# Query parts passed from SBUF to SBUF in a gated cross-attention and feed-forward kernel

**Profile.** One profiled execution on the slowest core, in us unless ns is written; L12 is line 12 of the kernel. 1 busy time (PEld: TensorE's weight loads), 2 busy tenths in 40 slices (PEclk: granted clock), 3 DMA queues, 4 the chain that ended last, 5 costly groups with the idle time before them and its releaser, 6 DMA issues.

```text
span 598.8 us, 8013 instructions
## 1 busy us (share of the span) xinstructions
PE 551.3 (92%) x2769; PEld 388.7 (65%) x2769; DVE 318.4 (53%) x434; ACT 242.7 (41%) x434; POOL 258.7 (43%) x317
## 2 busy tenths in 40 slices
PE   3799998999979898896988999999999999999995
PEld 2785655655546454553644578888888888888883
DVE  5577876558848778385784243343423433252223
ACT  1007774447737567373464522222223222222220
POOL 7544465435736657364243042525134422543222
PEclk9799996559979889598595999999999999999998
DMA  3767777566695967659510050001400140002001
GB/s 105 182 167 220 203 209 209 144 197 172 196 261 164 260 181 211 152 145 252 122 67 36 2 176 1 0 2 70 140 0 0 53 158 0 0 35 106 0 1 72
DMA packets 32307, 69.94 MB, mean 117 GB/s; under 512 B 3985, under 2 KB 15249, under 8 KB 29713
## 3 DMA queue, kind: packets, MB, share of 16 engines
q1 hardware_dynamic: 32272, 69.49, 41.0%
HBM read 52.18 MB, written 25.43 MB: 130 GB/s over the span
## 4 chain that ended last, share of the span: by engine, by line
PE 72%; DMA 11%; POOL 4%; DVE 4%; SPq 4%; issue 2%; ACT 2%; DVEq 0%; POOLq 0%
PE gu_ps L1134 27%; PE acc_ps L1145 14%; PE t_ps L965 9%; DMA q_st<-q_parts 8%; PE s_ps L947 8%; PE o_ps L979 8%; PE tr_ps L986 2%; DMA q_parts<-qt_parts 2%; DVE negmax L652 2%; PE t_ps L1009 1%; PE tr_ps L933 1%; POOL keys L500 1%; PE gu_ps L995 1%; SPq L289 1%; ACT probs L840 1%
## 5 line engine op out<-in xcount | busy, mean ns | idle before, releaser
L652 DVE TENSOR_REDUCE negmax<-s_ps 128x4 f32<-128x1024 f32 x128 | 152.6, 1221 | 84.9 <-PE s_ps L947 83.6
L840 ACT ACTIVATE probs<-t_ps 128x512 f32<-128x512 f32 x256 | 149.0, 595 | 76.1 <-PE t_ps L965 69.6
L1134 PE MATMUL gu_ps<-xt_hi,w_sb 128*128 128x512 f32 x352 | 139.7, 397 | 0.4 <-DVE hid L768 0.4
L1134 PE MATMUL gu_ps<-xt_lo,w_sb 128*128 128x512 f32 x352 | 138.8, 394 | 0.0
L965 PE MATMUL t_ps<-q_st,keys 67*128 67x512 f32 x256 | 125.8, 508 | 1.2 <-ACT probs L840 0.9
L947 PE MATMUL s_ps<-keys,q_st 65*128 65x256 f32 x512 | 98.2, 320 | 23.6 <-DMA q_st<-q_parts 22.6
L593 POOL TENSOR_TENSOR hid_lo<-hid,hid_hi 128x512 fp32r<-128x512 f32 x44 | 56.8, 1291 | 144.7 <-ACT hid_hi L901 144.7
L947 PEld LDWEIGHTS s_ps<-keys,q_st 65*128 65x128 f32 x512 | 87.4, 220 | 35.8 <-DMA q_st<-q_parts 22.5
L763 DVE SCALAR_TENSOR_TENSOR silu<-th,gu_ps 128x512 f32<-128x512 f32 x44 | 30.3, 688 | 136.9 <-ACT th L893 136.9
L965 PEld LDWEIGHTS t_ps<-q_st,keys 67*128 67x128 f32 x256 | 54.4, 219 | 73.7 <-ACT probs L840 49.2
L979 PE MATMUL o_ps<-probs,v_aug 128*32 128x512 f32 x512 | 82.7, 724 | 0.0
(11 more groups left out here) (59 smaller groups left out, 451.7 us busy)
## 6 DMA issues: line engine op xcount, KB each, us to landing
q_st<-q_parts SPq DMA_DIRECT2D x64, 256.0 KB, 5.0
w_scratch<-weights SPq DMA_DIRECT2D x16, 528.0 KB, 5.7
w_sb<-w_scratch SPq DMA_DIRECT2D x16, 528.0 KB, 6.6
q_parts<-qt_parts SPq DMA_DIRECT2D x64, 128.0 KB
x_ring<-x SPq DMA_DIRECT2D x8, 512.0 KB, 6.1
k_raw<-ctx_t SPq DMA_DIRECT2D x32, 128.0 KB, 3.1
x_scratch<-x_ring SPq DMA_DIRECT2D x8, 512.0 KB, 4.5
c_ln<-x_scratch SPq DMA_DIRECT2D x4, 1024.0 KB, 7.1
```

What stands on the lines that cost most here:

```text
L652: dve.tensor_reduce(negmax[u % 2][:, 4 * t:4 * t + 4], s_ps[t % 2][:, :, :], AX.X, ALU.max, negate=True).then_inc(max_done, 1)
L840: act.activation(probs[:, tt, i, :], t_ps[j % 2][:, :], ACT.Exp, scale=RSCALE).then_inc(exp_done, 1)
L1134: mm = pe.matmul(gu_ps[slot][:, half, :], as_kind(w[:, k, i * P:(i + 1) * P]), as_kind(part[:, k, :]), start=(k == 0 and part is xt_hi), s ...
```

**Old kernel.**

| | before |
|---|---|
| runs | 592.86, 609.21, 608.82 us; median 608.82 us |
| profiled execution, its own time | 600.63 us |
| its span | 598.8 us |
| granted TensorE clock over the span | 0.906 |
| PE busy | 551.3 us (92%) |
| DVE, POOL, ACT busy | 318.4, 258.7, 242.7 us (53, 43, 41%) |
| DMA: packets, moved | 32307 packets, 69.94 MB |
| first matmuls of the feed-forward (L1134) in the chain of waits | at 336.84 us |

**Computes.**

```python
def attention(q, k, v):              # q = layernorm(x); k = v = ctx; B, S, E = 8, 256, 512; D = 16
    qh = q.reshape(B, S, KV, G, D).transpose(0, 2, 3, 1, 4)      # KV = 8, G = 4
    kh = k.reshape(B, S, KV, D).transpose(0, 2, 1, 3)
    vh = v.reshape(B, S, KV, D).transpose(0, 2, 1, 3)
    scores = jnp.einsum('bkgsd,bktd->bkgst', qh, kh) / math.sqrt(D)
    out = jnp.einsum('bkgst,bktd->bkgsd', jax.nn.softmax(scores, axis=-1), vh)
    return out.transpose(0, 3, 1, 2, 4).reshape(B, S, E)

def ffn(x, gate_w, up_w, down_w, gate_s, up_s, down_s):
    g = jnp.einsum('th,ih->ti', x, gate_w) * gate_s
    u = jnp.einsum('th,ih->ti', x, up_w) * up_s
    return jnp.einsum('ti,hi->th', jax.nn.silu(g) * u, down_w) * down_s

x = x + jnp.tanh(g_xattn[0]) * attention(layernorm(x), ctx_512, ctx_512)
x = x + jnp.tanh(g_ffn[0]) * ffn(layernorm(x), ...)
```

**Patch.** The scratch `q_parts` and the functions `store_q` and `load_q` go. `pass_q` sends one unit's rows from `qt_parts` straight to its tile, in four transfers (two parts, two copies) of 128 rows of 1 KB. So that 16 neighbouring partitions of `q_st` receive 16 depths of 8 heads, the rows of x are written in the order (depth, head) when they are normalised. What waited for the store now waits for the arrival of a unit (`q_in`, 64 instead of 32 counts). The first load of `c_ln`, its moments and its normalisation, which lie over attention buffers, stand one step later.

```diff
-    q_parts = nc.dram_tensor("q_parts", [B, UNITS, D, 2, UH, S], F32).ap()
-            def store_q(b, c):
+            def pass_q(u):
+                b, k = divmod(u, UNITS)
+                c, j = divmod(k, 2)
                 sp.wait_ge(qt_lo_done, 2 * b + c + 1)
-                for j in range(2):
-                    for part in range(2):
-                        sp.dma_start(q_parts[b, 2 * c + j, :, part, :, :].rearrange("d h s -> h d s"),
-                                     qt_parts[c][:, part, j, :].bitcast(F32)).then_inc(qt_stored[2 * c + j], 16)
-            def load_q(u):
-                b, k = divmod(u, UNITS)
-                sp.wait_ge(qt_stored[k], 32 * (b + 1))
                 if u >= QSLOTS:
                     waited(sp, sp_passed)
                     sp.wait_ge(t_done, 2 * PAIRS * (u - QSLOTS + 1))
                 waited(sp, sp_passed)
-                src = q_parts[b, k].rearrange("d part h s -> (d part) h s")
-                for r in range(2):
-                    sp.dma_start(q_st[u % QSLOTS][r * 2 * D:(r + 1) * 2 * D, :, :].bitcast(F32), src).then_inc(q_in[u % QSLOTS], 16)
+                for part in range(2):
+                    rows = qt_parts[c][:, part, j, :].bitcast(F32)
+                    for r in range(2):
+                        at = r * 2 * D + part
+                        sp.dma_start(q_st[u % QSLOTS][at:at + 2 * D - 1:2, :, :].bitcast(F32),
+                                     rows).then_inc(q_in[u % QSLOTS], 16)
...
                 if first and k == 0:
                     place_maxima(1)
-                    store_q(1, 1)
                 if u + 4 < ALL:
-                    load_q(u + 4)
+                    pass_q(u + 4)
                 if u + 2 < ALL:
                     place_maxima(u + 2)
-                if k == 0 and not first and not last:
-                    store_q(b + 1, 1)
...
-                if b is NORMS and k == 1:
-                    for q in range(UNITS):
-                        sp.wait_ge(qt_stored[q], 32 * B)
+                if b is NORMS and k == 2:
+                    for v in (ALL - 4, ALL - 3):
+                        sp.wait_ge(q_in[v % QSLOTS], 64 * (v // QSLOTS + 1))
                         waited(sp, sp_passed)
                     sp.dma_start(c_ln[:, :, :], x1c_view[0]).then_inc(c_in, 16)
...
-                if k == 3 and norming:
-                    store_q(b + 2, 0)
...
+            def by_depth(row):
+                return row.rearrange("p (k d h) -> p k h d", k=UNITS, d=D)
+            def by_head(row):
+                return row.rearrange("p (k h d) -> p k h d", k=UNITS, d=D)
...
-                    pool.tensor_scalar(dst[:, t, :], src[:, t, :], rstd[:, t:t + 1], shift[:, t:t + 1],
+                    pool.tensor_scalar(to(dst[:, t, :]), of(src[:, t, :]), rstd[:, t:t + 1], shift[:, t:t + 1],
                                        ALU.mult, ALU.add).then_inc(done, 1)
...
                 pool.wait_ge(qt_copied, 2 * b + c + 1)
                 if reused:
-                    pool.wait_ge(qt_stored[2 * c], 32 * b)
-                    pool.wait_ge(qt_stored[2 * c + 1], 32 * b)
+                    for v in range(UNITS * (b - 1) + 2 * c, UNITS * (b - 1) + 2 * c + 2):
+                        pool.wait_ge(q_in[v % QSLOTS], 64 * (v // QSLOTS + 1))
...
-                    if b == LAST and k == 0:
+                    if b == LAST and k == 1:
                         norm_chunk(0, False)
```

More of the change, by code:

```diff
@@ L194, in build @@
         qt_lo_done = sem("qt_lo_done")
-        qt_stored = [sem(f"qt_stored{k}") for k in range(UNITS)]
         q_in = [sem(f"q_in{k}") for k in range(QSLOTS)]
@@ L328, in _ @@
             load_x(1)
-            store_q(0, 0)
             for k in range(2):
-                load_q(k)
-            store_q(0, 1)
-            load_q(2)
+                pass_q(k)
+            pass_q(2)
             load_v(0)
-            load_q(3)
+            pass_q(3)
             sp.wait_ge(x_normed, 2 * ST)
             load_x(2)
-            store_q(1, 0)
             place_maxima(0)
@@ L443, in _, with norm_tiles @@
                 pool.memset(tile[ZROW:DROWS, :, :].bitcast(F32), 1.0).then_inc(filled, 1)
-            def norm_tiles(rows, n, src, dst, tiles, done):
+            def by_depth(row):
+                return row.rearrange("p (k d h) -> p k h d", k=UNITS, d=D)
+            def by_head(row):
+                return row.rearrange("p (k h d) -> p k h d", k=UNITS, d=D)
+            def norm_tiles(rows, n, src, dst, tiles, done, to=lambda row: row, of=lambda row: row):
                 pool.wait_ge(moments_done, tiles)
@@ L465, in norm_batch @@
                     pool.wait_ge(qt_turned, 2 * b)
-                norm_tiles(b, ST, x_ring[b % XSLOTS], x_norm, ST * (b + 1), x_normed)
+                norm_tiles(b, ST, x_ring[b % XSLOTS], x_norm, ST * (b + 1), x_normed, by_depth, by_head)
             def queries_high(b, c, reused):
@@ L587, in norm_chunk @@
                     pool.wait_ge(qt_turned, 2 * B)
+                    for v in (ALL - 2, ALL - 1):
+                        pool.wait_ge(q_in[v % QSLOTS], 64 * (v // QSLOTS + 1))
                 norm_tiles(B + c, CT, c_ln, c_norm, ST * B + CT * (c + 1), c_normed)
@@ L796, in _ @@
                     step(b, k, False, b == LAST)
-                    if b is NORMS and k >= 2:
-                        for t in range(2 * k - 4, 2 * k - 2):
+                    if (b, k) in ((NORMS, 3), (LAST, 0)):
+                        for t in range(2 * (b - NORMS), 2 * (b - NORMS) + 2):
                             chunk_moments(0, t)
@@ L874, in step @@
                 if last and k == 2:
-                    for q in range(UNITS):
-                        act.wait_ge(qt_stored[q], 32 * B)
+                    for v in range(ALL - UNITS, ALL):
+                        act.wait_ge(q_in[v % QSLOTS], 64 * (v // QSLOTS + 1))
                     rows_high(0, 0, 1)
@@ L940, in scores @@
                 if t == 0:
-                    pe.wait_ge(q_in[u % QSLOTS], 32 * (u // QSLOTS + 1))
+                    pe.wait_ge(q_in[u % QSLOTS], 64 * (u // QSLOTS + 1))
                     pe.wait_ge(keys_done, 2 * b + h + 1)
```

**After the run.** The kernel now needs 8.0% less time.

| | before | after |
|---|---|---|
| runs of the first comparison | 592.86 to 609.21, median 602.51 us (4) | 546.64 to 547.57, median 547.23 us (4) |
| median of those within 1.5% of the fastest | 594.5 us (2) | 547.23 us (4) |
| profiled execution, its own time | 600.63 us | 546.95 us |
| its span | 598.8 us | 545.0 us |
| granted TensorE clock over the span | 0.906 | 0.987 |

The ratio of after to before is 0.9203, with a 95% interval of 0.9157 to 0.925. The fall is 47 us by the second row of the table and 54 us between the two profiled executions, from which the stretches and waits are read. The whole gain lies in the attention: it reaches the feed-forward 53.5 us earlier, of a difference of 53.8 us between the spans.

A forecast was written before the change was run, and what follows sets the result against it. The prediction took the attention stages to be bound by TensorE, which also stood still for query tiles. Its sum was 608.8 - 15 (waits) - 18 (clock) + 2 (costs) = 578 us, between 558 and 600 us.

The forecast's parts named there:

- The starting point, 608.8 us: Whole kernel before the change: the time of 608.8 us from which the forecast's terms were taken off.
- TensorE waits for query tiles, for two transfers in series and for a store ahead of the load: Attention: scores wait 22.6 us in ten places; store then load in series, and a store delays the next unit's load.
- About 15 of the 22.6 us of waits go: Attention scores: with the store gone and rows sent at first need, about 15 us of query-tile waits vanish.
- Part of it at the start: Start of the kernel: first hop of 3.1 us and its issue saved, less two more issues, within the 15 us.
- 18 us of clock come back: Attention, 60 to 120 and 240 to 300 us: half to two thirds of low-clock stretches go, returning 18 us.
- Costs of 2 us: 2 us added: short-row transfers may land later; feed-forward's first normalisation, one unit later on GpSimd, put at 0 to 3.
- The danger, four transfers of short rows landing 3 us later: In each of 32 units, transfers land 3 us or more later, clock stays low: about 628 us; chance of slower 0.10.

**Why the time fell by 8%, and by more than predicted.**

The main cause is measured: TensorE no longer waits for query tiles, and with these waits the half clock that followed them has gone. The waits were 22.6 us in the profiled execution before (600.6 us) and are 0.3 us in that after (546.95 us); between the first shifted product and the feed-forward the granted clock was 0.83 over 293 us and is 0.99 over 239 us. The clock is the larger part. For the same 1445 or so matmuls of that stretch TensorE was busy 268.2 us and is busy 224.7 us, 43.5 us less; it stood idle 24.8 us and now 14.3 us, 10.5 us less. (The ends of matmuls are modelled, so the split is good to a few us.) That the second follows from the first was tested: with five waits of together 23.6 us, for transfers that nobody else needs, put into the changed kernel it took 601.0 us instead of 547.2, and its clock over the same part was 0.83 again.

Why the tiles were late was tested with stores that nobody reads, put back into the changed kernel. At their old places in SyncE's order it took 571.0 us; with only the store of each batch's second half moved one step later, behind the next unit's pass, 549.7 us; with the passes then held until their stores had landed, 562.6 us; with all stores at the ends of later steps 548.8 us. So in the changed kernel a store ahead of the next unit's transfer in the same queue costs 21 to 26 us, a store that must land first 13 us, and the 8.4 MB 2 to 4 us, which the spread of the runs could also make.

Point by point, the terms of the forecast against what was measured:

- *The starting point, 608.8 us.* Too high. It was the median of three runs between 592.9 and 609.2 us; the waits and clocks to be taken off it were read in an execution of 600.6 us. These 8 us are in the miss of 31 us.
- *TensorE waits for query tiles, for two transfers in series and for a store ahead of the load.* Right, both parts measured. The store in the way of another unit was the larger of the two.
- *About 15 of the 22.6 us of waits go.* Too low for the tiles: 22.3 went. The failed assumption was that the rest would stay late; a unit's pass now goes out about 5 us earlier in both of the first units of a batch (72.3 for 77.7 us, 78.3 for 83.2 us), which is more than any of the ten waits but the longest (5.8 us). Of TensorE's idle time less went, 11 us over the whole span (47.5 to 36.3 us), because other waits grew: those for the maxima that GpSimd prepares from 4.3 to 9.4 us, one for VectorE from nothing to 4.8 us. With the five waits put in those for the maxima were 3.9 us between the first shifted product and the feed-forward, against 7.8 us without them, so their growth goes with the faster pace.
- *Part of it at the start.* Wrong: the first shifted product starts at 44.0 instead of 44.4 us. The first scores start earlier (21.4 for 22.5 us), and after the first maxima TensorE is still 2.0 us ahead (31.3 for 33.3 us), although the normalisation on GpSimd became slower. Then most of that is lost to the clock: TensorE has just waited 1.6 us, and two sets of eight matmuls (L1009, after L1002) take 1.85 and 1.52 us where they took 1.05 us before (granted clock 0.66 in 31 to 36 us).
- *18 us of clock come back.* This is the step that failed and the term that missed most: 43.5 us of TensorE's busy time came back. The forecast took a half to two thirds of two stretches, 60 to 120 and 240 to 300 us, which lost 13 and 16 us. But all of the long waits went, and the attention has low stretches outside these two as well: it lost 0.17 x 293 = 50 us of full clock before and 0.01 x 239 = 2 us after. The low level can outlast a wait by far: in 105 to 135 us of the kernel before PE was busy for 30.0 of 30 us, at a granted 0.50 to 0.52. The Trainium skill, *TensorE: Matmul & The Clock Gate*, "What's actually happening", has it that "the default state is throttled, and activity releases the throttle"; the fall after waits agrees with that, while those 30 us show that a fully busy PE did not bring the clock back here at once.
- *Costs of 2 us.* Too low, and in another place. TensorE now waits 4.8 us for VectorE at the weights' flag and runs on at a granted 0.84 in 270 to 284 us. VectorE works on two pieces of weights there (4.4 us) right behind moments of the feed-forward that the change moved one step later. The faster attention is not what brings the wait up: with the five waits put in, the attention was as slow as before (292 us) and this wait was 4.8 us again, where the kernel before has none. That leaves the moved moments as the likely cause; no run moves them alone.
- *The danger, four transfers of short rows landing 3 us later.* It did not come: one of 128 KB took 3.6 us from issue to landing in the median and 8.4 us at most, where the loads of 256 KB took 5.0 and 15.6 us. The Trainium skill, *DMA: Bandwidth & Descriptors*, "Why small descriptors are slow (HBM only)", says that transfers from SBUF to SBUF do not suffer the penalty of short pieces. The landing times in this trace agree as far as they go: no run here passes the same bytes in longer or in shorter rows.

So the direction and the mechanism held; the size of the clock term, above all, did not, and with it neither the predicted 578 us nor its lower bound of 558. Measured were 547.2.

What stays open: in the kernel before, moving the second store behind the next load gave 580.3 us; the changed kernel with stores at the same places and passes that wait for them took 562.6 us. Between them lie the loads out of DRAM against passes from SBUF, and a start with or without the hop, 18 to 20 us together, and no run parts these. The slower tail of the loads (15.6 for 8.4 us) is a candidate and no more.

**What to carry to other kernels.**

Read a wait of TensorE together with the granted clock behind it: with five waits put in, each microsecond of waiting cost 2.3 (53.8 / 23.6), so a term for waits that a change takes away needs its share of the low stretches, and when all of a kind go, all of these. The factor is no constant: with the stores back in their old order 8.2 us of waits came with 24 us of time (2.9), with the passes held until their stores had landed 10.0 us with 15 us (1.5). The granted clock tells them apart, 0.946 and 0.972 over the span. Look through the issuing queue in program order for transfers that are not urgent and stand ahead of one that is; moving a single call behind another was worth some 14 us without any change of data path. Transfers that kept the DMA engines busy for 98% of a stretch cost 2 to 4 us; the waits for query tiles were 1.8 us in all there.

**What the runs showed of the hardware.**

GpSimd writes its normalised rows in steps of 32 bytes now. Kernel after (duration ns min/median/max, first and last start us, forms), the permuted rows first, the plain ones of the feed-forward second:

```profile
L451 POOL TENSOR_SCALAR x_norm<-x_ring,rstd,shift x16: 1257/1316/1398, 8.1 to 203.0; 128x512 f32<-128x512 f32 x16
L451 POOL TENSOR_SCALAR c_norm<-c_ln,rstd,shift x16: 767/772/1013, 267.4 to 461.0; 128x512 f32<-128x512 f32 x16
```

The same operation of the same size takes 1.32 instead of 0.77 us (0.76 us for x_norm before). An issue by SyncE of a pass, whose 16 rows of a tile are every second partition, takes 0.60 us where that of a plain load took 0.42 us, 2.5 us for a unit's four. With hardly a wait for query tiles left (0.3 us), this costs nothing that shows.

The time of the kernels with many waits for tiles also spreads more: 592.9 to 609.2 us before, 597.4 to 605.4 us with the five waits put in, 546.6 to 547.6 us after.
